# A gated cross-attention and mixture-of-experts layer: transposing the softmax weights by DMA in whole key tiles only, with double-buffered halves and weighting per query tile

### What is the reference?

```python
# x (2, 512, 128), ctx_1024 (2, 77, 128), width 128, 8 heads of 128
ln = layernorm(layernorm(x), gamma_lat, beta_lat)
xn = layernorm(ctx_1024, gamma_media, beta_media)
q = (ln @ Wq + bq) * 128 ** -0.5
k, v = split(concatenate([ln, xn], axis=1) @ Wkv + bkv)        # 589 keys
attn = softmax(einsum("bhid,bhjd->bhij", q, k))
x = x + tanh(g_xattn) * (einsum("bhij,bhjd->bhid", attn, v) @ Wo + bo)
# feed-forward: top 2 of 8 experts, and one shared branch
xf = layernorm(x)
w = top2_weights(softmax(layernorm(xf) @ gate_w.T))
out = swiglu(xf, sWg, sWu, sWd)                                           # 128 -> 256 -> 128
for e in range(8):
    out += w[:, e] * swiglu(xf, Wg[e], Wu[e], Wd[e])
return x + tanh(g_ffn) * out
```

### What was edited?

1. `halves` has two buffers, by the parity of the unit, with 592 elements a row in place of 640. A DMA transpose now takes the 512 sequence keys of one query tile and one half: eight transposes of four 128x128 blocks for each unit, where there were four of ten blocks. A transpose of a high half is issued before the low half exists.
2. The 77 context keys are turned by TensorE (eight transposes for each unit into one PSUM bank) and copied out by ScalarE (`keep_context`).
3. TensorE weights one query tile at a time, with 128 columns a matmul over four key tiles, each as soon as both its transposes have landed; the context keys follow in three matmuls of 512 columns. A unit thus takes 51 matmuls for the weighting where it took 15.
4. GpSimd writes three of the four high halves and ScalarE one; the reciprocals of a unit are taken at once for all four tiles, and VectorE's order in a turn changes.
5. The feed-forward weights are loaded whole by one DMA at the start and split into halves in place, in nine parts of 768 columns (before: eight of 864), high and low halves interleaved in blocks of 256. The space for it comes from laying `wo` and `wo_bv` into `pt` and `xm` over `x_tok`.

```diff
@@ -22,7 +22,7 @@
 TILES = BATCH * QT
 KEYS = SEQ + CTX
 KT = QT + 1
-PADDED = KT * P
+ROW = 592
 UNITS = BATCH * HEADS
...
@@ -62,7 +62,9 @@
 PAIRS = (UNITS - PEELED) // 2
 WARM_UP = 13
 HELPED = 5
-W_PART = W_ALL // (2 * PAIRS)
+W_BLOCKS = W_ALL // INTER
+W_SLOTS = 3
+W_CHUNKS = W_BLOCKS // W_SLOTS
 V_COLS = BATCH * KT * INNER
...
@@ -132,15 +138,18 @@
         recip = sb("recip", [P, 2 * QT])
         scaled = sb("scaled", [P, 2 * QT])
-        halves = sb("halves", [P, QT, 2, PADDED], F16)
-        pt = sb("pt", [P, 2, 2 * KT, SEQ], F16)
-
-        w_f = sb("w_f", [P, 2, W_PART])
-        w_hi, w_lo = sb("w_hi", [P, W_ALL], F16), sb("w_lo", [P, W_ALL], F16)
+        halves = sb("halves", [P, 2, QT, 2, ROW], F16)
+        pt = sb("pt", [P, 2, 2 * QT, SEQ], F16)
+        pt_c = sb("pt_c", [CTX, 2, 2, SEQ], F16)
+        ident_h = sb("ident_h", [P, P], F16)
+        wo, wo_bv = (pt[:, n, :, :].rearrange("p k q -> p (k q)")[:, 0:2 * INNER].bitcast(F32).rearrange("p (h o) -> p h o", o=P)
+                     for n in range(2))
+
+        w_s = sb("w_s", [P, W_BLOCKS + W_SLOTS, 2, INTER], F16)
+        w_c = w_s[:, :, :, :].rearrange("p b a c -> p (b a c)")
...
@@ -213,34 +223,24 @@
             sp.dma_start(x_tok[:, QT:, :], token_tiles(d["x"], 1)).then_inc(ld_x[1], 16)
             sp.dma_start(wv_t, d["wv_t"]).then_inc(ld_wv, 16)
             sp.dma_start(wo[:, :, :], d["L0_xattn_Wo"].rearrange("(h e) o -> e h o", e=P)).then_inc(ld_wo, 16)
-            def weights(j, c):
-
-                sp.dma_start(w_f[:, c, :], d["w_ffn"][:, bass.ds(j * (2 * W_PART) + c * W_PART, W_PART)]).then_inc(ld_ffn[c], 16)
-
-            for c in range(2):
-                weights(0, c)
-
-            def transposed(u, p, first=False):
-
-                for t in range(QT):
+            sp.dma_start(w_raw[:, W_SLOTS * INTER:], d["w_ffn"]).then_inc(ld_ffn, 16)
+
+            def transposed(u, t, a, p):
+
+                if a:
                     sp.wait_ge(lo_done, u * QT + t + 1)
-                    if not first:
-                        sp.wait_ge(landed[t], u * 16)
-                    if t == 0 and not (isinstance(u, int) and u < 2):
-                        sp.wait_ge(weighed, u - 1)
-                    sp.dma_start_transpose(pt[:, p, :, t * P:(t + 1) * P],
-                                           halves[:, t, :, :].rearrange("q a k -> q (a k)")).then_inc(landed[t], 16)
-
-            transposed(0, 0, first=True)
-            def refill(j, c):
-
-                sp.wait_ge(w_lo_done, j * 2 + c + 1)
-                weights(j + 1, c)
-
-            for u in range(1, UNITS):
-                transposed(u, u % 2)
-                if u < 2 * PAIRS - 1:
-                    refill((u - 1) // 2, (u - 1) % 2)
+                elif t == QT - 1:
+                    sp.wait_ge(hi_act, u + 1)
+                else:
+                    sp.wait_ge(hi_pool, u * (QT - 1) + t + 1)
+                if u > 1 and a == 0:
+                    sp.wait_ge(weighed, (u - 1) * QT + t + 1)
+                sp.dma_start_transpose(pt[:, p, a * QT:(a + 1) * QT, t * P:(t + 1) * P],
+                                       halves[:, p, t, a, 0:SEQ]).then_inc(landed[p][t], 16)
+
+            for u in range(UNITS):
+                for t, a in ((0, 0), (1, 0), (0, 1), (2, 0), (1, 1), (3, 0), (2, 1), (3, 1)):
+                    transposed(u, t, a, u % 2)
             sp.wait_ge(y_added, BRANCHES)
...
@@ -260,14 +260,15 @@
             pool.memset(euler[:, :], math.e)
             pool.memset(minus_one[:, :], -1.0)
             pool.memset(mix[:, :], 1.0)
-            pool.memset(halves[:, :, :, KEYS:], 0.0)
             pool.iota(iota_i[:, :], pattern=[[1, EXPERTS]], base=0, channel_multiplier=0).then_inc(pool_step, 1)
             pool.wait_ge(pool_step, 2)
             pool.tensor_copy(iota[:, 0, :], iota_i[:, :])
             pool.affine_select(out=ident[:, :], in_=ident[:, :], compare_op=ALU.not_equal, fill=1.0, base=0,
-                               pattern=[[-1, P]], channel_multiplier=1).then_inc(consts, 1)
-
-            steps = [2]
+                               pattern=[[-1, P]], channel_multiplier=1).then_inc(pool_step, 1)
+            pool.wait_ge(pool_step, 3)
+            pool.tensor_copy(ident_h[:, :], ident[:, :]).then_inc(consts, 1)
+
+            steps = [3]
             def step(ins):
@@ -304,10 +305,13 @@
             def high(u, t, p):
-                pool.wait_ge(scaled_ready, u * 2 + t // 2 + 1)
-                if not isinstance(u, int) or u > 0:
-                    pool.wait_ge(landed[t], u * 16)
-                pool.tensor_scalar(halves[:, t, 0, 0:KEYS], probs[:, p, t, :], scaled[:, p * QT + t:p * QT + t + 1], 1.0,
+                if t == 0:
+                    pool.wait_ge(scaled_ready, u + 1)
+                if u > 1:
+                    pool.wait_ge(landed[p][t], u // 2 * 32)
+                    if t == 0:
+                        pool.wait_ge(ctx_turned, u - 1)
+                pool.tensor_scalar(halves[:, p, t, 0, 0:KEYS], probs[:, p, t, :], scaled[:, p * QT + t:p * QT + t + 1], 1.0,
                                    ALU.mult, ALU.mult).then_inc(hi_pool, 1)
...
@@ -356,7 +360,7 @@
                                    ALU.subtract).then_inc(h_lo_done[0], 1)
             def turn(u, p):
-                for t in (0, 2):
+                for t in range(QT - 1):
                     high(u, t, p)
...
@@ -454,17 +458,27 @@
                 act.activation(e, e, ACT.Exp, scale=-1.0, bias=shift[:, c], accum_out=denom[:, c]).then_inc(exp_done, 1)
             def high(u, t, p):
-                act.wait_ge(scaled_ready, u * 2 + t // 2 + 1)
-                if not isinstance(u, int) or u > 0:
-                    act.wait_ge(landed[t], u * 16)
-                act.activation(halves[:, t, 0, 0:KEYS], probs[:, p, t, :], ACT.Copy,
+                act.wait_ge(scaled_ready, u + 1)
+                if not isinstance(u, int) or u > 1:
+                    act.wait_ge(landed[p][t], pair_of(u) * 32)
+                    act.wait_ge(ctx_turned, u - 1)
+                act.activation(halves[:, p, t, 0, 0:KEYS], probs[:, p, t, :], ACT.Copy,
                                scale=scaled[:, p * QT + t:p * QT + t + 1]).then_inc(hi_act, 1)
-            def weights_high(j, c):
-
-                act.wait_ge(ld_ffn[c], j * 16 + 16)
-                act.activation(w_hi[:, bass.ds(j * (2 * W_PART) + c * W_PART, W_PART)], w_f[:, c, :], ACT.Copy,
-                               scale=S_W).then_inc(w_hi_done, 1)
+            def keep_context(u, p):
+
+                act.wait_ge(ctx_turned, u + 1)
+                act.wait_ge(weighed, u * QT)
+                act.activation(pt_c[:, p, :, :].rearrange("k a q -> k (a q)"), ps_t[0][0:CTX, :].bitcast(F16),
+                               ACT.Copy).then_inc(ctx_kept, 1)
+
+            def weights_high(c):
+
+                act.wait_ge(w_lo_done, c)
+                at = c * (W_SLOTS * INTER)
+                act.activation(w_c[:, bass.ds(at * 2, 2 * W_SLOTS * INTER)].rearrange("p (b a c) -> p b a c", a=2, c=INTER)[:, :, 0, :],
+                               w_raw[:, bass.ds(at + W_SLOTS * INTER, W_SLOTS * INTER)].rearrange("p (b c) -> p b c", c=INTER),
+                               ACT.Copy, scale=S_W).then_inc(w_hi_done, 1)
             def output(b):
...
@@ -485,16 +499,17 @@
             def turn(u, p, extra=None, ahead=True, behind=True):
-                if behind:
-                    high(u + 1, 1, 1 - p)
                 if ahead:
                     exponentials(u + 2, 0, p)
-                if extra:
-                    extra(0)
+                keep_context(u, p)
                 if behind:
                     high(u + 1, 3, 1 - p)
                 if ahead:
-                    for t in range(1, QT):
+                    exponentials(u + 2, 1, p)
+                if extra:
+                    extra(0)
+                if ahead:
+                    for t in range(2, QT):
                         exponentials(u + 2, t, p)
...
@@ -510,12 +525,14 @@
                 values_high(QUERY_JOBS + TOKEN_JOBS + n, at, CTX, n)
             for t in range(QT):
                 exponentials(1, t, 1)
-                if t % 2:
-                    high(0, t, 0)
+                if t == 1:
+                    high(0, QT - 1, 0)
+            act.wait_ge(ld_ffn, 16)
             with act.Fori(0, PAIRS) as j:
                 for c in range(2):
-                    weights_high(j, c)
+                    weights_high(j * 2 + c)
                     turn(j * 2 + c, c)
+            weights_high(W_CHUNKS - 1)
             for u in range(UNITS - PEELED, UNITS - 2):
                 turn(u, u % 2, {UNITS - PEELED: output, UNITS - 4: ffn_input}.get(u))
...
@@ -659,26 +677,31 @@
                 dve.tensor_scalar(w_att[:, bass.ds((p * QT + t) * KEYS, KEYS)], ps_s[bank][:, 0:KEYS], -EXP_SCALE, None,
                                   ALU.mult, ALU.min, accum_out=shift[:, c]).then_inc(shift_ready, 1)
```

(149 more changed lines are left out.)

### What did one profiled run look like?

One profiled execution on the slowest core, in us unless ns is written; L12 is line 12 of the kernel. 1 busy time (PEld: TensorE's weight loads), 2 busy tenths in 40 slices (PEclk: granted clock), 3 DMA queues, 4 the chain that ended last, 5 costly groups with the idle time before them and its releaser, 6 DMA issues.

```text
span 279.3 us, 5161 instructions
## 1 busy us (share of the span) xinstructions
PE 229.4 (82%) x1494; PEld 120.7 (43%) x1494; DVE 220.6 (79%) x534; ACT 161.6 (58%) x304; POOL 75.6 (27%) x108
## 2 busy tenths in 40 slices
PE   6869999539869868688858974976999999999992
PEld 2626444214324324243424432532356656656661
DVE  1998999775887878986897849886369999888885
ACT  2459897453665556765656537644357556556551
POOL 4530000210221121121212151215947491133221
PEclk9979999778998979997999999997999999999999
DMA  7700000389898997998699837986600000010001
GB/s 242 274 0 2 2 0 0 57 153 141 185 206 158 201 204 172 205 198 139 84 184 169 155 75 150 188 154 89 136 0 2 0 2 0 8 31 0 0 0 40
DMA packets 88935, 27.96 MB, mean 100 GB/s; under 512 B 84254, under 2 KB 87511, under 8 KB 88919
## 3 DMA queue, kind: packets, MB, share of 16 engines
q1 hardware_dynamic: 88720, 27.67, 49.4%
q10 hardware_dynamic: 199, 0.09, 0.1%
HBM read 6.26 MB, written 0.52 MB: 24 GB/s over the span
## 4 chain that ended last, share of the span: by engine, by line
DVE 35%; PE 18%; issue 16%; DMA 15%; POOL 7%; ACT 6%; DVEq 2%; SPq 0%; ACTq 0%; POOLq 0%
DMA pt<-halves 12%; DVE halves L673 9%; POOL halves L310 6%; DVE w_att L659 6%; DVE xm L835 5%; DVE v_lo L812 4%; ACT g_hi L530 4%; DMA x_tok<-in_x 2%; PE ps_o L892 2%; PE ps_o L894 2%; PE ps_o L893 2%; PE ps_s L892 2%; PE ps_s L894 2%; PE ps_s L893 2%; DVE z L580 2%
## 5 line engine op out<-in xcount | busy, mean ns | idle before, releaser
L673 DVE SCALAR_TENSOR_TENSOR halves<-w_att,scaled,halves 128x589 f16<-128x589 f32 x64 | 53.6, 840 | 22.8 <-POOL halves L310 18.5
L454 ACT ACTIVATE w_att<-w_att,shift 128x589 f32<-128x589 f32 (+1 forms) x64 | 49.9, 780 | 33.5 <-DVE w_att L659 33.5
L310 POOL TENSOR_SCALAR halves<-w_att,scaled 128x589 f16<-128x589 f32 x32 | 24.4, 762 | 145.1 <-DVE scaled L668 127.7
L892 PE MATMUL ps_o<-pt,v_hi 128*128 128x512 f16 (+1 forms) x80 | 32.9, 411 | 29.4 <-DMA pt<-halves 28.9
L659 DVE TENSOR_SCALAR_CACHE_REDUCE w_att<-ps_s 128x589 f32<-128x589 f32 (+1 forms) x64 | 49.1, 767 | 7.4 <-PE ps_s L894 7.3
L892 PE MATMUL ps_s<-kv_hi,g_hi 128*128 (+2 forms) x128 | 38.1, 304 | 7.8 <-DVE w_att L659 7.8
L460 ACT ACTIVATE halves<-w_att,scaled 128x589 f16<-128x589 f32 x32 | 25.1, 784 | 30.0 <-DVE scaled L668 29.9
L893 PE MATMUL ps_s<-kv_lo,g_hi 128*128 (+2 forms) x128 | 38.6, 302 | 0.0
L525 ACT ACTIVATE v_hi<-ps_s 128x512 f32<-128x512 f32 x36 | 21.5, 598 | 23.0 <-PE ps_s L894 22.8
L893 PE MATMUL ps_o<-pt,v_hi 128*128 128x512 f16 (+1 forms) x80 | 32.9, 411 | 0.0
L894 PE MATMUL ps_o<-pt,v_lo 128*128 128x512 f16 (+1 forms) x80 | 32.8, 410 | 0.0
(11 more groups left out here) (162 smaller groups left out, 432.4 us busy)
## 6 DMA issues: line engine op xcount, KB each, us to landing
w_f<-in_w_ffn SPq DMA_DIRECT2D x8, 432.0 KB, 3.5
pt<-halves SPq DMA_TRANSPOSE x64, 3.5
x_tok<-in_x SPq DMA_DIRECT2D x2, 256.0 KB, 5.0
w_att<-in_wk_t SPq DMA_DIRECT2D x1, 512.0 KB, 4.7
w_att<-in_wq_t SPq DMA_DIRECT2D x1, 512.0 KB, 5.9
w_att<-in_wv_t SPq DMA_DIRECT2D x1, 512.0 KB, 7.1
wo<-in_L_xattn_Wo SPq DMA_DIRECT2D x1, 512.0 KB, 7.9
out<-xm SPq DMA_DIRECT2D x1, 256.0 KB, 2.3
```

The source lines that it names most:

```text
L310: pool.tensor_scalar(halves[:, t, 0, 0:KEYS], probs[:, p, t, :], scaled[:, p * QT + t:p * QT + t + 1], 1.0, ALU.mult, ALU.mult).then_inc(h ...
L454: act.activation(e, e, ACT.Exp, scale=-1.0, bias=shift[:, c], accum_out=denom[:, c]).then_inc(exp_done, 1)
L673: dve.scalar_tensor_tensor(halves[:, t, 1, 0:KEYS], probs[:, p, t, :], scaled[:, p * QT + t:p * QT + t + 1], halves[:, t, 0, 0:KEYS], ALU. ...
L892: pe.matmul(dst, w[0], x[0], start=start, stop=False)
```

### How fast was the old version?

| | |
|---|---|
| measured, median of 3 | 281.89 us (281.12 to 282.21) |
| the profiled execution | 281.06 us, its span 279.3 us |
| busy TensorE / VectorE / ScalarE / GpSimd | 229.4 / 220.6 / 161.6 / 75.6 us |
| DMA queue of the transposes and loads | 27.67 MB, 49.4% of 16 engines' span |
| chain that ended last | VectorE 35%, TensorE 18%, issue 16%, DMA 15%, GpSimd 7%, ScalarE 6% |
| its largest group | the DMA transposes, 12% of the span |
| mean granted TensorE clock | 0.951 of full speed |

### Did it help?

Slower: a run takes 7.9% more time than it did.

The changed kernel takes 303.12 us (302.41 to 305.46, 4 runs) beside 281.5 us (280.28 to 282.21, 4 runs) for the kernel before. The ratio over all these runs is 1.0787, 95% interval 1.0715 to 1.0859; the two medians alone give 1.077. It is 7.9% slower, where 262 us was forecast.

What follows compares the result with a forecast made beforehand. The DMA queue was taken to bind before; after, VectorE and TensorE near 7.1 us plus 0.9 us friction make 8.0 us a turn. Fifteen turns gain 1.4 us each, 21 us, less a microsecond: 262 us, range 249 to 279 us.

Steps and rivals of the forecast that it cites:

- The bound before the change: Attention turn before the change: the DMA queue binds, its sixteen engines busy for all of 8.52 us; VectorE has 7.43 us.
- what is left per turn: Attention turn after: DMA 6 us, VectorE 7.1 us, TensorE 6.3 plus 0.5 us; with 0.9 us of friction, 8.0 us.
- the way to the other side: Transpose issuing: if 1.49 us doesn't shrink with four blocks, eight need some 11 us a turn, about 300 us; slower 0.11.
- the 1.49 us given beside it: Issuing queue before the change: the time one transpose of ten blocks was said to hold it.
- The other terms: Attention turn after, apart from issuing: DMA engines 6 us, VectorE 7.1 us, TensorE 6.3 plus 0.5 us, friction 0.9 us.
- Splitting the matmuls into 128 columns: TensorE's weighting: matmuls start 0.06 us apart, so twelve of 128 columns cost what three wide ones did.
- VectorE's 18.5 us of waiting for GpSimd: Attention before the change, over 141 us: making all factors at once takes away most of this wait.
- 21 us were forecast: Whole attention: fifteen turns, each 1.4 us shorter, gain 21 us.
- a microsecond was to be lost: After the attention: lost where the last unit's context copy joins the feed-forward, which else stays as it is.

### Why was the prediction wrong?

The main cause of the loss is the issuing of the DMA transposes. One takes the queue that issues it 1.26 us for four 128x128 blocks and 1.36 us for ten; the change doubled their number from four to eight a unit, and 8 x 1.26 = 10.1 us a turn is more than a turn took before, 8.5 us in the one that the prediction read and 9.4 us on average. In the changed kernel the queue of issues had hardly a gap (128 of them in 172.5 us, 1.35 us each); a turn took 10.7 us and the kernel 303.1 us. The kernel before, with its transposes split in two and nothing else changed, went from 280.4 to 314.4 us. The changed kernel with the two transposes of a query tile made into one, of nine blocks, went to 264.2 us.

**The bound before the change: read from half of the evidence.** The prediction said that the DMA queue binds, and read it from the busy share of the sixteen DMA engines, 1.02 in one turn. The engines were full in that turn and busy for 0.85 of the whole attention, but no run here shows that they set its time. And a queue has two costs, what its engines move and what its instructions take to issue, and the prediction took the first for both. Before the change the second was 4 x 1.36 = 5.4 us a turn plus some 0.6 us for a part of the weights, hidden under 8.5 us.

**The step that failed: what is left per turn.** The prediction counted 6 us for the DMA engines, 7.1 us for VectorE and 6.8 us for TensorE, and concluded that VectorE and TensorE would bind at 8.0 us. The issuing queue had no term in that sum. What the runs showed in its place is 1.257 us an issue, 10.1 us a turn. The issuing queue was named only as the way to the other side, at 11 us a turn and 300 us, which is nearly what came (10.7 us, 303.1 us), and got 0.11. That 11 us does not follow from the 1.49 us given beside it, which makes 11.9 us for eight; the median of all 64 issues, 1.36 us, makes 10.9 us. Nothing in the trace spoke for the low chance: all 64 transposes of the kernel before had ten blocks and took at least 1.252 us, so it showed no smaller issue for fewer blocks. The plain reading was to count each issue at its measured median, eight times.

**The other terms came near, as the kernel with half the issues shows; that its time came so near the forecast is in part luck.** With one transpose of nine blocks per query tile a turn in the loop took 7.75 us (8.0 forecast), with 7.01 us of VectorE (7.1 forecast) and 7.38 us of TensorE's busy time (6.8 forecast). Splitting the matmuls into 128 columns cost what was thought: twelve of them take 0.67 us where three wide ones take 0.65 us, by the distances of their starts. In the changed kernel's turn the DMA engines were busy for 0.48 of 10.71 us, which is 5.1 us (6 forecast), and of VectorE's 18.5 us of waiting for GpSimd 1.6 us were left. With eight blocks in one transpose (the low half then read from shifted columns) the kernel took 262.8 us, with nine 264.2 us, beside the 262 us forecast. But the stretch from the first to the last issue of a transpose only fell from 145.4 to 132.2 us, by 13.2 us where 21 us were forecast, and what follows it fell from 82.7 to 80.4 us where a microsecond was to be lost; in all 16 us were gained on the kernel before, not 20. Two turns where the rolled loop ends took 9.7 and 11.7 us, together about 6 us over the 7.75 us, and a later one, with the norms in it, 10.9 us. In the chain of the nine-block kernel at the end of the loop there stand the last part of the weights on ScalarE and VectorE (0.85 and 0.96 us), and TensorE waited 3.00 us for the copy of the first sequence's output; these were not tried apart.

**Fewer blocks took work off the DMA engines; what that gained is not shown.** Their busy time fell from 49.4% of 279.3 us to 35.6% of 301.7 us, from 138 to 107 us. At four issues a unit, nine blocks in place of eight changed the kernel by only 1.5 us, though that compares one run with a median of four; ten blocks with the rest of the change were not run.

**TensorE's share of the chain, 32%, was no cause.** With TensorE's eight transposes of the context keys, their copy and their three wide matmuls left out of each unit, TensorE's busy time fell by 10.7 us and ScalarE's by 15.0 us, and the kernel took 301.8 us; its ratio to the kernel before, 1.077, lies inside the changed kernel's interval, 1.0715 to 1.0859. With half the issues and all of TensorE's work kept, it took 264.2 us. TensorE stands in the chain because it weighs each tile as it lands: in the piece of the chain that was read, three issues of 1.2 us and a landing of 2.48 us came just before its matmuls.

**The parts of the change, priced.** The doubled issues cost about 39 us: 303.1 us with them, 264.2 us with half of them, a ninth block and no early start for the high halves. The rest of the change (fewer blocks, two buffers, factors made at once, weights loaded early, context keys on TensorE, weighting per tile) is worth 5.8% of the kernel before, interval 5.4% to 6.2%. How that is shared among them was not measured.

The Trainium skill, "DMA: Bandwidth & Descriptors", section "Rules for kernel authors", advises to join many small transfers into a large one and calls those under 64 KB mostly overhead. The direction is borne out here, and at twice that size: a transpose of four blocks moves 128 KB (4 x 128 x 128 x 2 bytes), and joining them in pairs took 40 us off the kernel. The same page of the Trainium skill, section "Silent corruption: two transposing streams in flight at once", says that transposes issued by two engines must not be in flight together; no run here tried to share the issues with ScalarE's queue.

### What carries over to other kernels?

Count the issues of a DMA queue as work of an engine: number times measured duration, beside what the sixteen DMA engines are busy. When one transfer is to be split in several, take the time of one issue from the trace as it stands, unless two sizes of it show that it shrinks. If the issues bind, lay the source so that one contiguous row holds all that is wanted and let a useless block travel along: the ninth block here cost about 1.5 us in the kernel (one run against four), the second issue of each query tile about 39 us.

### What did the runs show of the hardware?

The time for which a DMA transpose from SBUF to SBUF holds its issuing queue hardly depends on its size. The medians are of the changed kernel (4 blocks), the kernel before with its transposes split in two (5), the changed kernel with pairs of transposes made into one (8 and 9), and the kernel before (10):

| blocks of 128x128, float16 | median issue, us | from issue to landing, median, us |
|---|---|---|
| 4 | 1.257 | 2.5 |
| 5 | 1.276 | 2.6 |
| 8 | 1.240 | 3.3 |
| 9 | 1.332 | 3.4 |
| 10 | 1.360 | 3.5 |

From four to ten blocks the landing grows by 1.0 us and the issue by 0.1 us. A second effect was seen with the first. In one turn of the changed kernel (119.45 to 130.16 us of its span) TensorE had waited 1.67 us for a transpose just before it began weighting, and the granted clock was 0.84 of full speed on average, part of the turn at 1.2 GHz and the rest at 2.4 GHz; in one turn of the kernel with nine blocks, whose longest such wait was 0.37 us, it was 1.00. The slower clock did not set the time there: without the context keys' weighting the granted clock was 0.88 from the first to the last issue, against 0.92 in the changed kernel, and that stretch lasted 171.4 us against 172.5 us.
